# A decoder block on one core: new instruction orders, a merged first load, products of zeros, gates by tanh

**Trace summary.** One profiled execution on the slowest core, in us unless ns is written; L12 is line 12 of the kernel. 1 busy time (PEld: TensorE's weight loads), 2 busy tenths in 40 slices (PEclk: granted clock), 3 DMA queues, 4 the chain that ended last, 5 costly groups with the idle time before them and its releaser, 6 DMA issues. The chain is left out here.

```text
span 172.0 us, 3508 instructions
## 1 busy us (share of the span) xinstructions
PE 143.0 (83%) x1172; PEld 110.3 (64%) x1172; DVE 122.8 (71%) x311; ACT 79.1 (46%) x178; POOL 90.1 (52%) x160
## 2 busy tenths in 40 slices
PE   0699938997799798979999899899899981489980
PEld 0554535876666576848998799576756870268860
DVE  0059988796899998987654045639999999986451
ACT  2024642359385266343525774683686411205071
POOL 5546996003008588626660067548856921471773
PEclk9999996999999999999999999999999999659999
DMA  5990005689000001237284965313000000000024
GB/s 121 391 432 5 0 0 170 210 253 340 16 2 4 0 2 34 92 94 230 80 301 141 315 205 170 101 55 93 0 0 4 2 0 0 0 0 0 2 90 154
DMA packets 11489, 17.67 MB, mean 103 GB/s; under 512 B 1232, under 2 KB 8016, under 8 KB 11344
## 3 DMA queue, kind: packets, MB, share of 16 engines
q1 hardware_dynamic: 10272, 14.97, 26.0%
q0 software_dynamic: 768, 2.10, 3.7%
q10 hardware_dynamic: 432, 0.39, 1.0%
HBM read 11.69 MB, written 5.77 MB: 101 GB/s over the span
## 5 line engine op out<-in xcount | busy, mean ns | idle before, releaser
L497 POOL TENSOR_TENSOR early<-early 128x256 f32<-128x256 f32 x16 | 13.7, 878 | 18.5 <-ACT early L741 16.9
L1525 PE MATMUL psum<-wts,uT 128*128 128x400 f32 (+2 forms) x72 | 20.6, 425 | 1.0 <-ACT uT L855 0.6
L1140 DVE TENSOR_TENSOR early<-psum,con 128x1024 f32<-128x1024 f32 x16 | 18.7, 1217 | 1.4 <-PE psum L1588 0.9
L1727 PE MATMUL psum<-early,con 128*128 128x256 f32 x40 | 11.9, 450 | 7.2 <-POOL early L601 4.5
L1525 PE MATMUL psum<-wts,early 128*128 128x256 f32 x40 | 12.0, 442 | 5.8 <-DMA wts<-weights 5.8
L1525 PEld LDWEIGHTS psum<-wts,uT 128*128 128x128 f32 x72 | 12.5, 190 | 6.6 <-issue 2.2
L554 POOL DMA_INDIRECT og<-ys_d,pos x8 | 7.7, 967 | 14.2 <-DMA ys_d<-ys 12.4
L1727 PEld LDWEIGHTS psum<-early,con 128*128 128x128 f32 x40 | 8.4, 220 | 10.0 <-issue 8.8
L1121 DVE TENSOR_TENSOR early<-early 128x512 f32<-128x512 f32 x8 | 6.8, 854 | 11.0 <-ACT early L741 11.0
L1212 DVE TENSOR_TENSOR aT<-zsil,psum 128x512 f32<-128x512 f32 (+1 forms) x8 | 5.0, 621 | 13.6 <-ACT zsil L831 9.1
L1538 PE MATMUL psum<-wts,early 128*128 128x512 f32 x28 | 13.9, 635 | 0.0
(11 more groups left out here) (161 smaller groups left out, 371.2 us busy)
## 6 DMA issues: line engine op xcount, KB each, us to landing
xs_d<-zeros SPq DMA_DIRECT2D x2, 896.0 KB, 5.9
slot_w<-experts SPq DMA_DIRECT2D x7, 256.0 KB, 3.8
xs<-xs_d SPq DMA_DIRECT2D x6, 256.0 KB, 3.3
ys_d<-ys SPq DMA_DIRECT2D x6, 256.0 KB, 2.7
wts<-weights SPq DMA_DIRECT2D x1, 1426.0 KB, 9.2
x_sb<-x_rows SPq DMA_DIRECT2D x2, 512.0 KB, 7.0
x_sb<-experts SPq DMA_DIRECT2D x4, 256.0 KB, 4.0
out<-x SPq DMA_DIRECT2D x8, 128.0 KB, 1.7
```

The lines of the kernel that those rows point to most:

```text
L497: eng.tensor_tensor(dst[:, :, s, :], src[:, :, 1 - s, :], tab[:, :, s, :], ALU.mult)\
L1140: eng.tensor_tensor(probs[:, i % 2, 2 * half:2 * half + 2, :, :, :].rearrange("p g f m n -> p (g f m) n"), place("scores", i)[:, 2 * half: ...
L1525: last = eng.matmul(dst, lhsT[:, k, :], w[:, k, :], start=(k == 0), stop=(k == KT - 1))
L1727: last = eng.matmul(dst[:, (l - l0) * D:(l - l0 + 1) * D], ident, fpv[:, c, a:a + D], start=(m == 0), stop=(m == l))
```

**Starting point.**

| | before |
|---|---|
| time, median of 3 runs | 173.95 us (173.07 to 175.94) |
| the profiled execution: time | 173.83 us |
| its span | 172.0 us |
| TensorE busy (share of the span) | 143.0 us (83%) |
| VectorE busy | 122.8 us (71%) |
| ScalarE busy | 79.1 us (46%) |
| GpSimd busy | 90.1 us (52%) |
| granted TensorE clock, mean | 0.97 |
| ScalarE table loads | 8, of 1283 ns each |

**Reference program.**

```python
# 1. gated linear attention with decay, 16 heads of 16
q, k = rotate(silu(x @ Wq)), rotate(silu(x @ Wk)); v = x @ Wv
o = causal_decayed_attention(q, k, v)          # chunks of 128 with a carried state
x_ = o * sigmoid(x @ Wg1 @ Wg2)
o = x_ * rsqrt(mean(x_ * x_, per head) + 1e-6) * weight
f1 = o @ Wo
# 2. four experts, chosen by token id: f2 = silu(h @ Wg[e].T) * (h @ Wu[e].T) @ Wd[e].T
#    all three weight arguments are the same array (ctx_2048)
# 3. causal attention over the 4 entries of the first axis, per position
x = silu(x_prev * conv0 + x * conv1)
q, k, v, g = silu(x @ Wq), x @ Wk, x @ Wv, x @ Wg
#    rotary q and k, router by argmax of two logits, o = (q k^T * scale * mask) v
f3 = (silu(g) * per_head_layernorm(o)) @ Wout
```

**Modification.** All five instruction lists and BANKS are in another order. The first tile of x lies in the weights' array ahead of the query weights, so that one transfer brings both. Four products of zeros stand in front of the first real product. The gate is tanh(g/2) + 1, which is twice the sigmoid; the factor is taken up by the epsilon of the norm behind it. The call that loads the square root's table stands later in ScalarE's list.

```diff
             def load_first_tile():
-                eng.dma_start(xT[:, 0, :, :], two(xt_d[:, 0:KT * P])).then_inc(S_("xT_in0"), 16)
-                eng.dma_start(wts[:, W_Q:W_K], w_d[:, W_Q:W_K]).then_inc(S_("wq_in"), 16)
+                eng.dma_start(wts[:, W_X:W_K], w_d[:, W_X:W_K]).then_inc(S_("first_in"), 16)
...
-            def sigmoid_gate(c):
+            def tanh_gate(c):
...
-                eng.activation(gate[:, L * c:L * c + L, :], place("gate", c)[:, :, 0:D], ACT.Sigmoid)\
+                eng.activation(gate[:, L * c:L * c + L, :], place("gate", c)[:, :, 0:D], ACT.Tanh, scale=0.5)\
...
-                eng.tensor_tensor(og[:, i, :], place("back", i)[:, 0:D], gate[:, i, :], ALU.mult)\
+                eng.scalar_tensor_tensor(out=og[:, i, :], in0=gate[:, i, :], scalar=1.0, in1=place("back", i)[:, 0:D],
+                                         op0=ALU.add, op1=ALU.mult)\
...
             def proj_qk(i):
...
                 if i == 0:
-                    eng.wait_ge(S_("wq_in"), 16)
-                    project(dst[:, 0:D], xT[:, 0, :, :], w_q)
+                    eng.wait_ge(S_("zeros"), 1)
+                    for _ in range(WARM):
+                        eng.matmul(dst[:, 0:D], zeros[:, 0:P], zeros[:, :], start=True, stop=True)
+                    eng.wait_ge(S_("first_in"), 16)
+                    project(dst[:, 0:D], turned_x(0), w_q)
```

The end of TensorE's list, and of VectorE's from `weigh_values(5)` on:

```diff
# TensorE
             project_a(7)
+            sum_pairs(1)
             project_b(6)
-            sum_pairs(0)
             project_b(7)
-            sum_pairs(1)
             sum_pairs(2)
+            transpose_f(0)
+            project_out(0)
+            transpose_f(1)
+            project_out(1)
             sum_pairs(3)
             sum_pairs(4)
-            transpose_f(0)
-            transpose_f(1)
-            project_out(0)
             transpose_f(2)
-            project_out(1)
             project_out(2)
...
# VectorE
             weigh_values(5)
+            head_rstd(0)
+            gate_values(1)
+            gate_values(2)
+            head_var(2)
+            pair_weights(2)
+            pair_dots(6)
             turn_queries_add(7)
-            head_var(0)
-            pair_dots(6)
+            weigh_pairs(6)
             pair_dots(7)
-            gate_values(0)
-            head_var(1)
-            weigh_pairs(6)
+            weigh_values(6)
             weigh_pairs(7)
-            weigh_values(6)
-            head_rstd(0)
+            head_rstd(1)
             weigh_values(7)
...
```

More of the change, by code:

```diff
@@ L39 @@
 C_END = C_TRIL + L * L * H
-W_Q, W_K = 0, KT * D
-W_V = 2 * KT * D
+W_X = 0
+W_Q = W_X + KT * P
+W_K = W_Q + KT * D
+W_V = W_K + KT * D
 W_G1 = W_V + KT * D
@@ L58 @@
 SLOTS = 7
+WARM = 4
 ITEMS = [(0, 1), (1, 3), (3, 5), (5, 7)]
@@ L103 @@
 BANKS = [
[L104 to L127, removed]
+    [("turn", 0), ("qk", 5), ("scores", 1), ("att", 1), ("qk", 6), ("turn", 3), ("scores", 3), ("turn", 5),
+     ("scores", 5), ("onT", 1), ("back", 5), ("scores", 6), ("wo", 5), ("up", 5), ("up", 7), ("down", 7),
+     ("fproj", 0), ("h2T", 4), ("fvk", 5), ("fout", 4)],
@@ new lines @@
+    [("qk", 1), ("v", 0), ("turn", 1), ("scores", 1), ("rank", 0), ("scores", 3), ("att", 3), ("scores", 5),
+     ("att", 5), ("v", 6), ("scores", 6), ("att", 7), ("onT", 5), ("wo", 7), ("xsT", 3), ("up", 2), ("down", 3),
+     ("h2T", 3), ("fvk", 3), ("h2T", 6), ("fproj", 6), ("fout", 0)],
+    [("qk", 2), ("scores", 1), ("back", 0), ("v", 3), ("scores", 3), ("low", 1), ("scores", 5), ("turn", 6),
+     ("scores", 6), ("att", 6), ("back", 6), ("onT", 4), ("onT", 6), ("down", 1), ("h2T", 0), ("h2T", 2),
+     ("fproj", 3), ("fvk", 2), ("fproj", 5), ("fvk", 6), ("fT", 1), ("fout", 3)],
@@ new lines @@
+    [("qk", 4), ("scores", 1), ("v", 2), ("scores", 3), ("att", 2), ("scores", 5), ("wo", 2), ("scores", 6),
+     ("xsT", 0), ("up", 1), ("down", 2), ("down", 5), ("h2T", 1), ("sums", 1), ("fT", 0), ("fout", 1)],
+    [("scores", 0), ("low", 0), ("gate", 0), ("scores", 2), ("v", 4), ("state", 3), ("scores", 4), ("back", 2),
+     ("gate", 1), ("back", 4), ("wo", 3), ("scores", 7), ("wo", 6), ("xsT", 2), ("down", 0), ("xsT", 4),
+     ("xsT", 6), ("h2T", 5), ("fvk", 7), ("fout", 2)],
+    [("qk", 3), ("scores", 0), ("turn", 2), ("gate", 0), ("scores", 2), ("state", 1), ("turn", 4), ("scores", 4),
+     ("att", 4), ("gate", 1), ("turn", 7), ("onT", 3), ("scores", 7), ("back", 7), ("up", 3), ("xsT", 5),
+     ("down", 4), ("fproj", 2), ("fvk", 1), ("fvk", 4), ("sums", 4), ("fT", 4)],
@@ new lines @@
+    [("qk", 0), ("v", 1), ("scores", 0), ("state", 0), ("att", 0), ("gate", 0), ("scores", 2), ("back", 1),
+     ("qk", 7), ("v", 5), ("scores", 4), ("onT", 0), ("back", 3), ("gate", 1), ("wo", 0), ("onT", 2), ("v", 7),
+     ("scores", 7), ("onT", 7), ("xsT", 1), ("xsT", 7), ("fproj", 4), ("sums", 0), ("sums", 2), ("sums", 3)],
+    [("scores", 0), ("gate", 0), ("scores", 2), ("state", 2), ("scores", 4), ("gate", 1), ("wo", 1), ("scores", 7),
+     ("wo", 4), ("up", 0), ("up", 4), ("up", 6), ("down", 6), ("fvk", 0), ("fproj", 1), ("h2T", 7), ("fproj", 7),
+     ("fT", 2), ("fT", 3)],
@@ L327, in freed @@
                 return [("pos", 1)]
-            return [({"qk": "qk_silu", "v": "v_copied", "low": "low_copied", "gate": "gate_sig", "att": "oT_copied",
+            return [({"qk": "qk_silu", "v": "v_copied", "low": "low_copied", "gate": "gate_tanh", "att": "oT_copied",
                       "back": "gated", "state": "state", "onT": "onT_copied", "wo": "ln0_sum", "xsT": "xsT_copied",
@@ L416, in _ @@
             load_tokens_of(0)
+            load_rows(0)
+            load_output_weights()
+            load_rows(1)
+            load_values_weights()
             load_tokens_of(1)
-            load_values_weights()
-            load_output_weights()
             load_constants()
+            clear_sorted(0)
             load_ffn()
             choose(0, 0)
-            choose(0, 2)
+            choose(1, 0)
+            fetch(0, 0)
             clear_sorted(1)
-            fetch(0, 0)
             choose(0, 3)
-            choose(1, 1)
             fetch(0, 3)
[L429 to L438, removed]
+            choose(1, 2)
             choose(0, 1)
             fetch(0, 1)
-            choose(1, 2)
+            load_slots(0, 0)
+            load_slots(0, 3)
+            load_slots(0, 2)
+            load_slots(0, 1)
+            choose(1, 1)
+            choose(0, 2)
+            fetch(0, 2)
+            choose(1, 3)
             fetch(1, 0)
@@ L448, in _ @@
             load_slots(1, 2)
+            load_slots(1, 3)
+            store_sorted(2)
             store_sorted(1)
-            store_sorted(2)
             store_sorted(3)
-            load_slots(1, 3)
             fetch(1, 3)
+            store_sorted(4)
             store_sorted(5)
-            store_sorted(4)
             store_sorted(6)
@@ L636, in _ @@
             rope_table(0)
+            rope_table(1)
             sine_part(0)
@@ L697, in _ @@
             ln_root(1, 5)
+            ln_shift(1, 5)
+            turn_queries_sine(2)
             ln_root(1, 6)
-            ln_shift(1, 5)
+            turn_queries_sine(3)
             ln_shift(1, 6)
-            turn_queries_sine(2)
-            turn_queries_sine(3)
             ln_root(1, 7)
             ln_shift(1, 7)
+            weigh_values(1)
             route_weights(1)
-            weigh_values(1)
+            weigh_values(2)
             turn_queries_sine(5)
+            weigh_values(3)
+            route_weights(2)
             turn_queries_sine(6)
-            route_weights(2)
-            weigh_values(2)
-            weigh_values(3)
             turn_queries_sine(7)
             weigh_values(5)
-            weigh_values(6)
-            weigh_values(7)
             scale_values(0)
@@ L912, in _ @@
             silu_qk(0)
+            scale_wo()
             silu_qk(1)
@@ L915, in _ @@
             silu_qk(3)
+            copy_v(0)
             spread_qk(0)
+            copy_v(1)
+            silu_qk(4)
+            silu_qk(5)
             spread_qk(1)
-            copy_v(0)
-            silu_qk(4)
             spread_qk(2)
+            copy_oT(0)
             copy_low(0)
[L922 to L925, removed]
+            tanh_gate(0)
+            copy_oT(1)
+            silu_qk(6)
+            square_o(0)
             copy_v(2)
-            copy_oT(1)
             spread_qk(3)
[L929 to L932, removed]
             copy_v(3)
             copy_v(4)
-            sigmoid_gate(1)
+            silu_qk(7)
+            square_o(1)
+            spread_qk(4)
+            copy_v(5)
+            copy_low(1)
+            spread_qk(5)
             copy_oT(2)
             copy_oT(3)
-            spread_qk(5)
+            copy_onT(0)
+            copy_oT(4)
             square_o(2)
             square_o(3)
[L941 to L944, removed]
+            copy_oT(5)
+            tanh_gate(1)
             copy_onT(1)
-            silu_qk(7)
-            copy_v(5)
```

(225 more changed lines are left out.)

90 lines of the change are left out of this document (41 added, 49 removed).

**Outcome.** Run time went down by 7.4%.

The changed kernel took 160.70 us (median of 10 runs, 159.48 to 161.14); the kernel before, in the same series, 173.47 us (172.35 to 175.94). The ratio is 0.9265, 95% interval 0.9228 to 0.9301: 12.8 us less. A ratio and its interval compare the faster executions of both kernels alone while a median is over all of them, so the two can differ by up to about one per cent. The profiled execution took 162.19 us with a span of 160.4 us, a little above the timed runs.

What follows compares the result with a forecast made beforehand. The prediction took TensorE as the bound, waiting at both ends and nearly always busy in the middle; 2 + 5.5 + 1 = 8.5 us off 173.95 us gave 165.5 us, range 161 to 171.

Steps and rivals of the forecast that it cites:

- the sum 2 + 5.5 + 1: Whole kernel: 2 us at the start, 5.5 us at the end, 1 us from table loads, together 8.5 us off 173.95 us.
- the place where a bad order could stall TensorE: Attention stage: a late-input call ahead of a ready one stalls TensorE 12 us, giving 177.5 us; slower had chance 0.07.
- The head: Start of TensorE's work: products of zeros fill idle time, so most first-tile and some second-tile products run faster, 2 us.
- The last layer, 5.5 us: End: square roots and four tiles' output move into waits before the last sums; about 6 plus 1 to 2, less 2.
- the 2 us that the prediction took off: End of the last layer: some 2 us come back, since the last two tiles' norm chain is no longer hidden.
- The table loads, 1 us: ScalarE: gate by tanh needs no table change beside silu; six of eight 1.28 us loads go, most in waits, 1 us.

**Why the prediction was wrong, point by point.**

The forecast was 165.5 us, 161 to 171; the time is 160.7 us. The direction was right, the gain was 12.8 us in place of 8.5.

**The main cause is the order of the calls.** With the merged load, the products of zeros and the gate by tanh, but all lists and banks in the old order, the kernel is only 2.3 us faster than before (ratio 0.9868, 0.9785 to 0.9951). The other 10.5 us are order: the last layer's order alone undone gives 5.6 us back (166.3 us), and what is left, 12.8 - 2.3 - 5.6 = 4.9 us, was made ahead of the last layer. The traces, one execution each, split the earlier end of TensorE's last product into the same three parts. The first two are read at the last expert product, which ends at 109.80 us before, at 106.17 with the old orders and at 102.79 in the new kernel; the third is the time from there to the last output product, 57.4 us before and 53.0 after.

| us gained | forecast | by the times | by the traces |
|---|---|---|---|
| merged load, zeros, tanh | 3 | 2.3 | 3.6 |
| order ahead of the last layer | none | 4.9 (the rest) | 3.4 |
| order of the last layer | 5.5 | 5.6 | 4.4 |
| together | 8.5 | 12.8 | 11.4 |

Part of the 3.6 us may be the clock of the one execution traced of the kernel before: from 18.7 to 28.3 us it was granted 0.83, the other two kernels 1.00. The 4.9 us are a difference, and hold as far as the parts add up.

**The step that failed: the sum 2 + 5.5 + 1 had no term for the order ahead of the last layer.** The prediction named the attention stage only as the place where a bad order could stall TensorE. It is where a better one paid: the last attention product ends at 65.9 us in the new kernel and at 69.8 us with the old orders. The term that was put at nothing measured 3.4 to 4.9 us. The hint stood in the profile before: TensorE waited 2.96 us for `pos`, the result of placing the tokens, ahead of the first scores, and from 18.7 to 28.3 us it was busy for 6.2 us of 9.6 at a granted clock of 0.83. A stretch like that has something to win for whoever reorders it; the average of 83% hid it.

**Within the attention stage one move is needed, and is not enough.** VectorE's 5 us of small steps that place the tokens no longer stand ahead of its first mask, the step that TensorE's next attention products wait for. Put back alone, they cost 8.8 us (169.5 us), more than the whole order ahead of the last layer had gained; 6.3 us of it remain when their products stand in a bank that does not hold the first scores back (167.0 us). Moved alone in the kernel before, with a free bank, they gave nothing (ratio 1.0015, 0.9953 to 1.0077): in the execution traced the second attention products came 4.3 us earlier, then a wait for the gate and a lower clock used up all but 1.5 us by the fourth. In the new order TensorE is busy from 18.7 to 44.4 us for 24.8 of 25.7 us. Which further calls are needed for that, of any of the five lists, the runs do not tell apart; that stays open.

**The head, "2 us, all on the path" from the products of zeros: the zeros were over-sized.** The fourth tile was done 2.85 us earlier, but with the zeros left out 1.75 us of that remain, as the first product then still starts at 4.81 us in place of 5.84; the sum had no term for the merged load. The zeros' 1.10 us are 0.27 us at the first transposition, which waits for VectorE: it counts the tokens until 13.9 us and then has to rotate the first tile. Left out, the zeros cost nothing that can be measured (161.0 against 160.7 us). A gain on one engine is on the path only as far as the next step waits for that engine. The merged load was not undone alone.

**The last layer, 5.5 us: the size about right, one step of it not.** Undone it costs 5.6 us, and the waits of 4.3 us and 1.2 us in front of the last sums come back, with 0.47 us an instruction behind them. But the 2 us that the prediction took off, for the last two tiles' norm chain at the end, did not come there: behind its last sums TensorE waits 0.25 us once, and from its last product to the end of the span it is 4.6 us, 4.8 before. A wait of 2.46 us for the first tiles' scaled values, which the prediction did not name, stands ahead of the first transposition of the layer. That this wait is about as long as the 2 us taken off is luck.

**The table loads, 1 us: neither shown nor refuted.** Six of eight went: four by tanh (with the old orders and tanh four are left) and two by the order of ScalarE's list. With sigmoid again the kernel took 161.8 us, 1.1 us more, but the intervals of the two ratios overlap, and the last expert product ends at the same time in both traces (102.7 and 102.8 us). A load took 1283 ns in the profile. The Trainium skill, "ScalarE: Activation LUTs", section "What ACT_TABLE_LOAD costs", gives the same 1283 ns and a drain of some 1380 ns with each. The trace shows no such drain: one load lies from 39.45 to 40.73 us, the activation ahead of it ends at 39.44 us and the next begins at 40.75 us, so the measured 1.28 us a load is what counts.

**What to carry to other kernels.**

Where lists are worked in order, look in each stage for a chain of small steps whose result is wanted late and which stands ahead of work that another engine waits for; price it by the stretch, the waiting engine's idle time and the lower clock behind it. Here such a move paid only where the engine that it freed had ready work behind, so when a change reorders everything, give the reordered stretch a term of its own in the sum and not only a place among the risks. Before counting a gain on one engine, name the engine for which the next step waits.

**What the runs showed of the hardware that was not expected.**

A wait of the same length did not cost the same clock in two executions. In the kernel before, a wait of 2.96 us ahead of the first scores went with a granted clock of 0.83 from 18.7 to 28.3 us, and the scores took 1.66 us; with the old orders and the new first load the wait was 2.95 us, the clock stayed at 1.00, and they took 1.18 us. These are one execution each, and executions of the kernel before differed in their mean granted clock from 0.943 to 0.990; whether the kernel or the execution makes the difference is not shown.

Some of VectorE's small steps took about three times as long while GpSimd was at work. With the placing early in the new kernel, three additions of 2 elements took 1.91 us, beside GpSimd's products in the same microseconds; late, with GpSimd idle, 0.56 us. VectorE's timeline with the placing early:

```profile
20.04 1.91 DVE L1081 TENSOR_TENSOR first<-first,tiles_of 128x2 f32<-128x2 f32 x3
21.99 0.19 DVE L1082 SCALAR_TENSOR_TENSOR ranks<-first,psum 128x32 f32<-128x32 f32 x1
```

The step behind them, which has one input in PSUM, took 0.19 us early and late. The Trainium skill, "SBUF — State Buffer", section "Who interferes with whom", says that a VectorE instruction with two SBUF inputs contends with a GpSimd instruction that reads SBUF; the trace agrees, with 1.91 against 0.56 us. Two steps with one input in SBUF were longer too, 0.57 and 0.52 us in place of 0.17. No run moved GpSimd's work alone, so the cause is read from the overlap and not shown by experiment. The whole chain took 5.1 us early, in the kernel before, and 3.0 us late, in the new one.
